# Order of TensorE and VectorE work in the odd steps of a fused recurrent mixer and FFN kernel

### What does this kernel compute?

```python
xn = layernorm(x)                                   # (4, 256, 512)
zxbcdt = xn @ in_proj_w.T                           # gate 8192, x 8192, B and C 8*128 each, dt 128
xBC = silu(causal_conv(xBC, conv_w, taps=4) + conv_b)
x, B, C = split(xBC)                                # 128 heads of 64, 8 groups
dt = softplus(dt + dt_bias);  A = -exp(A_log)
y = chunked_scan(x * dt, exp(segment_sum(A * dt)), B, C) + D * x
y = y * silu(gate)
y = y * rsqrt(mean(y * y over its group) + 1e-5) * norm_w
s = y @ out_proj_w.T
g = silu((silu(xn @ gate_w.T) * (xn @ up_w.T)) @ down_w.T)   # ternary weights with scales
out = x + s * g
```

### What does the change do?

In odd steps TensorE's order `x_transposes(prev), ffn, x_transposes(own), put_out` becomes `x_transposes(prev), put_out, x_transposes(own), ffn`; `from_prev` and `from_own` stay last. VectorE's order behind `decayed_gram` was `ffn, x_dt_own, conv (second half of x), skip` and becomes `conv, x_dt_own, skip, ffn`. The two conditions around `decayed_gram` are folded into one call, with the same effect, since b is 0 in step 1. Even steps, ScalarE, GpSimd and the DMA queues keep their programs.

```diff
@@ VectorE, odd steps
                         x_dt_prev(b)
-                        if s == 1:
-                            decayed_gram(0)
-                        if s > 1:
-                            decayed_gram(b)
+                        decayed_gram(b)
+                        conv(block_of(a, 1))
+                        x_dt_own(b)
+                        skip(b)
                         ffn(s - FFN_FROM)
-                        x_dt_own(b)
-                        conv(block_of(a, 1))
-                        skip(b)
                         if c >= 1:
                             add_group(c // 2)
@@ TensorE, odd steps
                         x_transposes(b, prev)
-                        ffn(s - FFN_FROM)
-                        x_transposes(b, own)
                         if c >= 0:
                             put_out(c)
+                        x_transposes(b, own)
+                        ffn(s - FFN_FROM)
                         from_prev(b)
                         from_own(b)
```

### Where does the old version spend its time?

One profiled execution on the slowest core, in us unless ns is written; L12 is line 12 of the kernel. 1 busy time (PEld: TensorE's weight loads), 2 busy tenths in 40 slices (PEclk: granted clock), 3 DMA queues, 4 the chain that ended last, 5 costly groups with the idle time before them and its releaser, 6 DMA issues.

```text
span 355.6 us, 7654 instructions; the slowest of 8 cores (344.1 to 355.6 us)
## 1 busy us (share of the span) xinstructions
PE 301.8 (85%) x2246; PEld 259.8 (73%) x2246; DVE 257.0 (72%) x517; ACT 276.4 (78%) x508; POOL 265.7 (75%) x133
## 2 busy tenths in 40 slices
PE   0628689799999999999999989998999889986764
PEld 0528678688887978878887868896889778874643
DVE  3423749297948898687959697788778895969663
ACT  0525699998869998897799798889888997975320
POOL 3004509997998969995999699986999599959500
PEclk9985999999999999999999999999999999999697
DMA  4996895699979996879969965976496757740000
GB/s 93 288 106 249 234 329 208 205 233 280 299 232 276 313 305 216 230 223 340 327 180 312 327 243 151 340 236 241 134 322 229 271 175 235 229 129 2 1 1 29
DMA packets 20920, 78.00 MB, mean 219 GB/s; under 512 B 2832, under 2 KB 4368, under 8 KB 19472
## 3 DMA queue, kind: packets, MB, share of 16 engines
q1 hardware_dynamic: 17856, 65.81, 59.6%
q0 software_dynamic: 1728, 11.01, 10.3%
q10 hardware_dynamic: 1296, 0.70, 1.6%
HBM read 77.18 MB, written 0.33 MB: 218 GB/s over the span
## 4 chain that ended last, share of the span: by engine, by line
PE 27%; DMA 21%; issue 16%; ACT 16%; DVE 11%; POOL 6%; SPq 2%; DVEq 1%; ACTq 1%; POOLq 0%
DMA w_raw<-in_w_items 18%; PE p_x L895 11%; ACT w_hi L402 6%; POOL w_lo L317 5%; PE p_o L926 4%; PE p_g L912 4%; DMA ffn_w<-in_up_t 3%; DVE decay L630 3%; ACT L421 3%; ACT decay L444 2%; ACT y_hi L429 2%; PE p_t L947 2%; PE p_bc L1007 2%; PE p_y_own L977 2%; PE p_t L940 1%
## 5 line engine op out<-in xcount | busy, mean ns | idle before, releaser
L317 POOL TENSOR_TENSOR w_lo<-w_raw,w_hi 128x1024 fp32r<-128x1024 f32 x101 | 252.9, 2532 | 65.3 <-ACT w_hi L402 65.1
L402 ACT ACTIVATE w_hi<-w_raw 128x1024 fp32r<-128x1024 f32 (+1 forms) x105 | 107.4, 1055 | 20.0 <-DMA w_raw<-in_w_items 19.8
L615 DVE SCALAR_TENSOR_TENSOR x_conv<-p_x,conv_cols,x_conv 128x255 f32<-128x255 f32 (+2 forms) x192 | 77.6, 474 | 14.3 <-ACT x_conv L413 13.9
L895 PE MATMUL p_x<-xn_hi,w_hi 128*128 128x256 f32 x256 | 74.7, 292 | 2.9 <-DVE x_conv L615 2.9
L895 PE MATMUL p_x<-xn_lo,w_hi 128*128 128x256 f32 x256 | 73.3, 286 | 0.0
L895 PE MATMUL p_x<-xn_hi,w_lo 128*128 128x256 f32 x256 | 73.2, 286 | 0.0
L895 PEld LDWEIGHTS p_x<-xn_hi,w_hi 128*128 128x128 f32 x256 | 50.0, 195 | 4.0 <-issue 3.2
L895 PEld LDWEIGHTS p_x<-xn_lo,w_hi 128*128 128x128 f32 x256 | 50.0, 195 | 0.3
L895 PEld LDWEIGHTS p_x<-xn_hi,w_lo 128*128 128x128 f32 x256 | 49.9, 195 | 0.0
L444 ACT ACTIVATE decay<-decay,cum 128x128 f32<-128x128 f32 x128 | 38.4, 396 | 3.3 <-DMA decay<-cum_rows_dram 3.3
L630 DVE TENSOR_TENSOR decay<-decay,gram_own 128x1024 f32<-128x1024 f32 x16 | 38.6, 2412 | 0.4 <-ACT decay L450 0.4
(11 more groups left out here) (125 smaller groups left out, 576.1 us busy)
## 6 DMA issues: line engine op xcount, KB each, us to landing
w_raw<-in_w_items SPq DMA_DIRECT2D x104, 512.0 KB, 7.3
decay<-cum_rows_dram SPq DMA_DIRECT2D x8, 1024.0 KB, 9.9
ffn_w<-in_gate_t POOLq DMA_DIRECT2D x4, 896.0 KB, 13.4
ffn_w<-in_up_t POOLq DMA_DIRECT2D x4, 896.0 KB, 9.7
ffn_w<-in_down_t POOLq DMA_DIRECT2D x3, 1024.0 KB, 9.5
ffn_scale<-in_gate_s SPq DMA_DIRECT2D x4, 224.0 KB, 13.3
ffn_scale<-in_up_s SPq DMA_DIRECT2D x4, 224.0 KB, 10.9
x_tok<-in_x SPq DMA_DIRECT2D x2, 256.0 KB, 3.9
```

The source lines that it names most:

```text
L317: pool.tensor_tensor(wlo[n % NSPLIT][:, cs], raw[n % NRAW][:, cs], whi[n % NSPLIT][:, cs].bitcast(F32), ALU.subtract).then_inc(lo_pool, 1)
L402: act.activation(whi[n % NSPLIT][:, cs], raw[n % NRAW][:, cs], ACT.Copy).then_inc(w_hi_done, 1)
L615: dve.scalar_tensor_tensor(dst[:, s:], src[:, 0:n - s], cw[:, col, TAPS - 1 - s:TAPS - s], dst[:, s:], ALU.mult, ALU.add).then_inc(taps, 1)
L895: last = pe.matmul(bank[:, t * T:t * T + n], w[:, ks], a[:, k, T - n:T], start=k == 0 and m == 0, stop=k == KH - 1 and m == 2)
```

### What were the times without the change?

| | |
|---|---|
| time, median of 3 runs (lowest to highest) | 357.12 us (356.31 to 357.76) |
| profiled execution, its own time | 357.19 us |
| its span, slowest core (all cores) | 355.6 us (344.1 to 355.6) |
| TensorE busy | 301.8 us, 85% |
| ScalarE busy | 276.4 us, 78% |
| GpSimd busy | 265.7 us, 75% |
| VectorE busy | 257.0 us, 72% |
| chain that ended last, by engine | PE 27%, DMA 21%, issue 16%, ACT 16%, DVE 11%, POOL 6% |
| one out projection (12 matmuls) as the chain has it | 2.83 us |
| granted TensorE clock, mean of the slowest core | 0.971 |

### What was expected?

In the second half the chain of waits was taken to run through VectorE in odd steps and TensorE in even ones; 357.1 + 2.5 + 0.3 = 359.9 us, 8 times in 10 between 356.8 and 363.0 us.

### Did it help?

Run time went up by 2.5%.

The changed kernel takes 365.7 us (median of 4 runs, 364.4 to 368.67) against 357.44 us before in the same comparison; the ratio is 1.0246 with a 95% interval of 1.0201 to 1.029. It is slower by about 8.3 us, where 2.8 us were forecast, and it lies outside the range. The profiled execution took 364.4 us.

A forecast was written before the change was run, and what follows sets the result against it.

The forecast's parts named there:

- the first half: Before step 9: chain through weight DMA, GpSimd and ScalarE absorbs most of the delay; none to 2.5 us taken there.
- the stall: ScalarE, from step 9 on: waits about 2 us for later FFN transposes; its pauses and GpSimd's should hide most.
- the late `x_dt_own`: VectorE, odd steps: starts 1.75 us later, about 0.85 us stays per pair, 2.5 us for steps 9, 11 and 13.
- 0.81 of slack and 0.15 of overlap: TensorE: 0.81 us slack ahead of the y transposes and perhaps 0.15 us overlap take up part of the 1.75 us.
- `gated` should end when it did, since VectorE only permutes.: VectorE: the change removes no work and only permutes, so `gated` should end when it did; no us added.
- The forecast's other side: TensorE's gaps pace all odd steps: 0.74 and 0.43 us lost in 8 pairs, 347.7 us; faster by over 0.5%: 0.10.

### Why was the prediction right in its direction and wrong in its size?

The main cause: VectorE runs a 2.4 us conv ahead of `x_dt_own` and the FFN read, the two things for which TensorE has to wait at the end of each odd step. With VectorE's new order alone, TensorE's order being the old one, the kernel took 365.2 us, 1.66% more than the kernel before it ran beside, against 2.46% with the whole change (365.7 us); the six pairs of steps from step 3 to step 15 (an odd step and the even one behind it, read from one `decayed_gram` of an odd step to the next) sum to 235.15 and 235.62 us, against 227.52 us before (mean of the eight cores). With both reads put back ahead of the conv in the changed kernel, pairs of the first half (steps 3 to 9) were back at the 37.6 us of before.

That cause is enough for the loss, but in the second half (steps 9 to 15) it is not the only one. The same kernel with both reads put back took 366.21 us in all, no less than the changed one: TensorE's new order, through the stall of ScalarE described below, kept `gated`, the result of VectorE that the y transposes need, late; TensorE waited about 2.7 us for it, and the clock fell behind that wait in 19 of 24 pairs. No kernel was run that mends both.

The 8.1 us in these pairs come apart by two runs that mend one thing after another. With the wait of TensorE filled by matmuls whose result nobody reads they sum to 232.65 us, so 3.0 us were the clock. With ScalarE's late FFN read moved behind three high parts as well, so that ScalarE doesn't stall for it, they sum to 231.12 us, so 1.5 us were the stall. The last 3.6 us (231.12 - 227.52) are put down to the late `x_dt_own` itself, since the least pairs are then those of the kernel with VectorE's order alone (38.35 and 38.56 us against 38.34 and 38.54): 1.4 us in the first half and 2.2 us in the second. The forecast had 2.5 us for the late `x_dt_own`, 0.3 us for the stall and the first half, and nothing for the clock. The shares hold for this order of mending: a fall of the clock makes 1.0 us in a pair of the second half with the stall, and 1.5 us in the kernel with VectorE's order alone, which has no stall.

- **VectorE's late x_dt_own.** The forecast had it start 1.75 us later, with 0.85 us of that left in a pair of steps once TensorE's slack was used up, 2.5 us for the second half. This step held: 1.74 us later, and in the kernel with VectorE's order alone the shortest pair grew by 0.74 us in the first half (37.60 to 38.34) and 0.80 us in the second (37.74 to 38.54). The forecast's own terms (1.75 less 0.81 of slack and 0.15 of overlap) give 0.79 us rather than 0.85.
- **The first half.** The forecast took from none to 2.5 us there, as the chain of waits ran through weight DMA, GpSimd and ScalarE, and its sum has 0.3 us for this and for ScalarE's stall together, without a working. Both terms were too small. In the changed kernel the least pair of steps 3 to 9 went from 37.60 to 38.29 us, and the mean from 38.01 to 38.85 us, 2.5 us for three pairs, 1.4 of them without the clock's part. A chain that passes elsewhere does not tell how near the next path is; the least pair of all cores in the kernel before (37.60 us in the first half, 37.74 in the second) would have said that both halves had nearly the same floor.
- **The clock, the term left out, and the largest miss (3.0 us).** The sum priced a wait of TensorE at its own length. In the changed kernel TensorE stood still about 1.9 us in steps 3 to 7 and 3.1 us in steps 9 to 13, in one piece, and behind 21 of these 48 waits the granted clock fell to 0.50 for about 3.5 us. In the second half a pair took 39.1 us without such a fall and 40.05 with it; in a kernel with VectorE's order alone it was 38.56 and 40.09. Filling the wait with matmuls took all the falls away, with every real wait of the changed kernel still in the program, and the time went from 2.46% to 0.95% above that of the kernel before beside it (365.7 and 362.54 us). The Trainium skill, "TensorE: Matmul & The Clock Gate", Part 1, says of the gate that "the default state is throttled, and activity releases the throttle". The filled wait agrees with that, at a granted clock of 1.00.
- **"`gated` should end when it did, since VectorE only permutes."** This step failed from step 9 on. The late FFN transposes stall ScalarE 2.14 us, GpSimd's next low part starts 2.19 us later, and VectorE's `decayed_gram` of the even step then waits longer for GpSimd's instruction: 2.6 us instead of 1.5. The forecast saw the stall and took the pauses of ScalarE and GpSimd to hide most of it; they hid the work, but the phase between GpSimd and VectorE moved, which cost 1.5 us. Two pairs of rows show it. Step 10, GpSimd and VectorE, kernel before:

```profile
211.46 8.09 POOL L317 TENSOR_TENSOR w_lo<-w_raw,w_hi 128x1024 fp32r<-128x1024 f32 x3
```
```profile
213.43 1.51 DVE L630 TENSOR_TENSOR decay<-decay,gram_own 128x1024 f32<-128x1024 f32 x1
```

The same in the changed kernel:

```profile
215.74 8.09 POOL L317 TENSOR_TENSOR w_lo<-w_raw,w_hi 128x1024 fp32r<-128x1024 f32 x3
```
```profile
216.60 2.61 DVE L630 TENSOR_TENSOR decay<-decay,gram_own 128x1024 f32<-128x1024 f32 x1
```

One low part lasts 2.4 us. Before, the first of the three ends at about 213.86 us and the multiply ends at 214.94, 1.08 us behind; after, at about 218.13 and 219.21, also 1.08 us behind. So in both the multiply takes some 1.08 us of its own, and the rest is a wait for the instruction under way: VectorE comes 1.97 us into it before, and 0.86 us into it after. GpSimd's next low part, which starts while the multiply is still at it, takes 3.4 us in place of 2.4 in both kernels. The Trainium skill, "SBUF — State Buffer", "SBUF: two separate sides", says that VectorE and GpSimd share a pair of SBUF ports, and calls it an exclusive lock that the instruction that comes first holds to its end; on VectorE's side that goes for one with two SBUF inputs beside a GpSimd instruction that reads SBUF. These rows, where both conditions hold, agree. With ScalarE's order mended so that it doesn't stall, the multiply was back at 1.53 us and each pair of the second half went from 39.1 to 38.57 us.

- **What TensorE's new order is worth.** The forecast's other side gave 347.7 us if TensorE's 0.74 and 0.43 us gaps set the pace. They didn't: with TensorE's order alone the kernel took 373.81 us, as VectorE, in its old order, waited 0.75 us for the late FFN item in the first half, and the even step's multiply went to 3.07 us there. With both of VectorE's reads ahead of the conv, TensorE had no wait at the end of the odd steps 3 to 7 and at most 0.77 us in steps 9 to 13, and the shortest pair of the first half was still 37.59 us (37.60 before): closing these gaps did not lower the floor.

What stays open: why the clock falls behind some of these waits and not behind others of the same length. A long single wait is not needed either: in the kernel before, on core 7, it fell to 0.50 at 202.4 us, behind waits of 1.18 and 0.58 us with eight matmuls between them.

### What carries over to other kernels?

When an engine's operations are only permuted, look for the ones that another engine waits for: moving 2.4 us of work that nobody awaits ahead of them costs that engine nothing and the other one a wait. Price a wait of TensorE by two figures, its length and what the clock does behind it; short waits brought together into one of 2 to 3 us cost 1.0 to 1.6 us more here whenever the clock fell, and a run with the wait filled by matmuls whose result nobody reads separates the two. Where a VectorE instruction with both inputs in SBUF runs beside GpSimd, its time depends on how far GpSimd is into its own, so a delay "hidden in a pause" can come back on VectorE. And where two engines' orders change together, test each alone and mend them together: mending one left the other's wait, and the time stayed at 366 us.

### What did the runs show of the hardware?

- The granted TensorE clock was 0.50 for about 3.5 us behind 21 of 48 waits of 1.7 to 3.1 us in the changed kernel; the same kernel with the wait filled kept 1.00. It fell behind waits at other places too: 2.27 us ahead of a projection, 1.8 to 2.7 us ahead of transposes.
- A multiply of 128x1024 with both inputs in SBUF took 1.5, 2.6, 3.07 or 3.37 us on VectorE, by how long GpSimd's 2.4 us instruction still had to run; the part behind the end of GpSimd's instruction was 1.08 or 1.09 us in each of the four.
- Adding 12 to 22 useless matmuls to an odd step made six pairs of steps 3.0 us shorter (235.62 to 232.65 us).
